# Decay-weighted graph aggregation: mask bytes stored plane by plane, two LayerNorm steps on ScalarE, new order in the head

### What does this kernel compute?

```python
def reference(x, adj, weight, bias):              # x 4096x64 f32, adj 4096x4096 f32 of 0 and 1
    m = mean(x, -1); v = var(x, -1)
    h = maximum((x - m) / sqrt(v + 1e-5), 0.0)
    support = h @ weight                          # weight 64x64
    mask = (adj != 0)
    rank = cumsum(mask, axis=1)
    deg = rank[:, -1:]
    k = minimum(deg, 100.0)
    pos = rank - (deg - k)
    w = mask * where(pos > 0, 0.5 ** (k - pos), 0.0)
    return x + w @ support + bias
```

### Which lines change?

The mask bytes of a tile were in the order of its columns. They are now stored in planes: a plane holds one pair of neighbouring columns of every run of 16 (or 8), and the planes follow each other. `mask` therefore reads adj_b in pairs of bf16 that lie one run apart and writes contiguously; the tree's additions take whole halves of contiguous words; `column` addresses the weights of TensorE in the new order. The two means and the variance are computed by ScalarE instead of VectorE, all additions of bias are two instead of four, the weight is loaded on the SP queue behind x instead of on ScalarE's, the head's operations stand in a new order on VectorE, ScalarE and TensorE, and STARTS, LAGS and the slots of `mask` and the tree change.

```diff
--- before.py
+++ after.py
@@ -51,8 +51,8 @@
 
     MARKS = [1, 1, 1, 2, 2, 0, 2, 2, 0, 2, 2, 0, 2, 2, 0, 0, 0, 0]
 
-    STARTS = [0, 5, 6, 14, 23, 27, 34, 40, 46, 51, 57, 63, 68, 74, 80, 85, 91, 97]
-    LAGS = [7, 5, 8, 11, 11, 10, 11, 10, 10, 11, 11, 12, 12, 12, 11, 11, 10, 9]
+    STARTS = [0, 5, 6, 14, 23, 27, 34, 40, 45, 51, 57, 63, 68, 74, 80, 85, 91, 97]
+    LAGS = [7, 4, 10, 9, 9, 9, 10, 8, 9, 9, 8, 12, 11, 11, 11, 10, 9, 8]
 
     SIGNED = {}
     PIECES = 8
@@ -143,6 +143,9 @@
         sq_ready = sem("sq_ready")
         sq_sum_ready = sem("sq_sum_ready")
         ln_step = sem("ln_step")
+        var_ready = sem("var_ready")
+        rough_ready = sem("rough_ready")
+        rstd_ready = sem("rstd_ready")
         std_ready = sem("std_ready")
         h_turned = sem("h_turned")
         h_t_ready = sem("h_t_ready")
@@ -186,6 +189,15 @@
         def spread(tensor, f):
             return per_row(tensor, f).unsqueeze(3).to_broadcast([P, RUNS, T // RUNS // 2, D])
 
+        RUNS_OF = [CHAINS[UNIT_OF[n]] * P for n in range(NT)]
+        def planes_of(n):
+            return masks[:, (n + SHIFT) % RING, :].rearrange("q (j r e) -> q j r e", r=RUNS_OF[n], e=2)
+        def in_planes(tensor, n):
+            return tensor.rearrange("q (r j e) -> q j r e", r=RUNS_OF[n], e=2)
         def plain(u):
 
             return slice(MARKS[u] * CHAINS[u] * P, SIZES[u] * CHAINS[u] * P)
@@ -199,6 +211,9 @@
         @block.sync
         def _(sp):
             sp.dma_start(half_of(x_sb, 0), half_of(x.rearrange("(p t) d -> p t d", t=T), 0)).then_inc(x_loaded[0], 16)
+            sp.wait_ge(w2_zeroed, 2)
+            sp.dma_start(w2[0:D, 0:D], weight).then_inc(weight_loaded, 16)
+            sp.dma_start(w2[D:2 * D, D:2 * D], weight).then_inc(weight_loaded, 16)
             for u in range(NU):
                 sp.wait_ge(rows_done[u % ACCS], u // ACCS + 1)
                 rows = slice(FIRST[u], FIRST[u] + SIZES[u])
@@ -234,19 +249,23 @@
         @block.scalar
         def _(act):
             act.dma_start(half_of(x_sb, 1), half_of(x.rearrange("(p t) d -> p t d", t=T), 1)).then_inc(x_loaded[1], 16)
-            act.wait_ge(w2_zeroed, 2)
-            act.dma_start(w2[0:D, 0:D], weight).then_inc(weight_loaded, 16)
-            act.dma_start(w2[D:2 * D, D:2 * D], weight).then_inc(weight_loaded, 16)
             act.dma_start(bias_b[:, :], bias.rearrange("(a d) -> a d", a=1).to_broadcast([P, D]))\
                .then_inc(bias_loaded, 16)
+            act.wait_ge(w2_zeroed, 1)
             nc.scalar.activation(warm[:, :], warm[:, :], ACT.Sqrt)
 
             def square(f):
                 act.wait_ge(cen_ready[f], 1)
                 nc.scalar.activation(half_of(sq, f), half_of(cen, f), ACT.Square).then_inc(sq_ready, 1)
 
+            def means(f):
+                act.wait_ge(sum_ready, f + 1)
+                nc.scalar.activation(per_row(mean, f), per_row(row_sum, f), ACT.Copy, scale=1.0 / D).then_inc(mean_ready, 1)
             def root():
-                act.wait_ge(ln_step, 1)
+                act.wait_ge(sq_sum_ready, 2)
+                nc.scalar.activation(var_eps[:, :], sq_sum[:, :], ACT.Copy, scale=1.0 / D, bias=EPS).then_inc(var_ready, 1)
+                act.wait_ge(var_ready, 1)
                 nc.scalar.activation(std[:, :], var_eps[:, :], ACT.Sqrt).then_inc(std_ready, 1)
 
             def turn_h(i):
@@ -269,8 +288,8 @@
                 if n >= RING:
                     u = UNIT_OF[n - RING]
                     act.wait_ge(chain_ready[u % FLIGHT], taken_until(u) + TAKEN[u])
-                at = slice(j * N // PIECES, (j + 1) * N // PIECES)
-                nc.scalar.activation(masks[:, (n + SHIFT) % RING, at].bitcast(i8), adj_b[:, n % LOADS, at],
+                runs = slice(j * RUNS_OF[n] // PIECES, (j + 1) * RUNS_OF[n] // PIECES)
+                nc.scalar.activation(planes_of(n).bitcast(i8)[:, :, runs, :], in_planes(adj_b[:, n % LOADS, :], n)[:, :, runs, :],
                                      ACT.Sign).then_inc(signs_ready, 1)
 
             def weigh(u, b):
@@ -289,13 +308,15 @@
                 nc.scalar.activation(powers[:, c, b, cols].bitcast(i16), chain[c][:, cols], ACT.Relu,
                                      bias=(MAX_NEIGH + 1) * STEP).then_inc(powers_ready[c], 1)
 
+            means(0)
+            means(1)
             square(0)
+            square(1)
             turn_h(0)
             turn_h(1)
-            square(1)
+            root()
             turn_h(2)
             turn_h(3)
-            root()
             for g in range(SLOTS):
                 for c in range(FLIGHT):
                     for u in range(c, NU, FLIGHT):
@@ -304,11 +325,10 @@
                 for n in SIGNED:
                     if 0 <= g - SIGNED[n] < PIECES:
                         signs(n, g - SIGNED[n])
-                if g == 0:
-                    part(1, 0)
                 if g == 1:
                     part(0, 0)
                 if g == 2:
+                    part(1, 0)
                     part(2, 0)
                     part(3, 0)
                 if g == 3:
@@ -329,6 +349,7 @@
         def _(dve):
 
             def mask(n):
                 if n in SIGNED:
 
                     dve.wait_ge(signs_ready, PIECES * (1 + sum(m < n for m in SIGNED)))
@@ -339,42 +360,40 @@
                 if n >= RING:
                     u = UNIT_OF[n - RING]
                     dve.wait_ge(chain_ready[u % FLIGHT], taken_until(u) + TAKEN[u])
-                nc.vector.tensor_scalar(masks[:, (n + SHIFT) % RING, :], adj_b[:, n % LOADS, :], 0.0, 1.0,
+                nc.vector.tensor_scalar(planes_of(n), in_planes(adj_b[:, n % LOADS, :], n), 0.0, 1.0,
                                         ALU.not_equal, ALU.mult).then_inc(mask_ready, 1)
 
-            def halve(u, ins, outs, length, done):
-                at = ins.rearrange("q (c t) -> q c t", t=2 * length)
-                return nc.vector.tensor_tensor(outs, at[:, :, 0:length],
-                                               at[:, :, length:2 * length], ALU.add).then_inc(done, 1)
+            def halve(u, ins, outs, done):
+                h = outs.shape[2]
+                return nc.vector.tensor_tensor(outs, ins[:, :, 0:h], ins[:, :, h:2 * h], ALU.add).then_inc(done, 1)
+            def words(room, u, planes):
+                k, w = SIZES[u], planes * CHAINS[u] * P
+                return room[:, 0:k * w].rearrange("q (k w) -> q k w", k=k)
 
             def halve_1(u):
                 n, k = FIRST[u], SIZES[u]
                 at = (n + SHIFT) % RING
                 dve.wait_ge(mask_ready, n + k)
-                halve(u, masks[:, at:at + k, :].rearrange("q k n -> q (k n)").bitcast(u16),
-                      part1[:, 0:k * N // 4].rearrange("q (c t) -> q c t", t=STEPS[u] // 4), STEPS[u] // 4, halved)
+                halve(u, masks[:, at:at + k, :].bitcast(u16), words(part1, u, STEPS[u] // 4), halved)
 
             def halve_2(u):
 
                 if CHAINS[u] == 4:
                     return
-                k = SIZES[u]
                 dve.wait_ge(halved, halved_until(u) + 1)
-                halve(u, part1[:, 0:k * N // 4], part2[:, 0:k * N // 8].rearrange("q (c t) -> q c t", t=STEPS[u] // 8),
-                      STEPS[u] // 8, halved)
+                halve(u, words(part1, u, 4), words(part2, u, 2), halved)
 
             def halve_3(u):
-                k, h = SIZES[u], CHAINS[u]
                 dve.wait_ge(halved, halved_until(u + 1))
                 if u == 0:
                     dve.wait_ge(rests_ready, 2)
                 if u >= SUMS:
                     dve.wait_ge(later_ready, FIRST[u - SUMS + 1])
-                at = (part2[:, 0:k * N // 8] if h == 2 else part1[:, 0:k * N // 4])\
-                    .rearrange("q (k c t) -> q k c t", k=k, t=2)
-                nc.vector.tensor_tensor(runs_of(sums, sums_4, u)[:, :, 0:h * P], at[:, :, :, 0], at[:, :, :, 1],
-                                        ALU.add).then_inc(sums_ready, 1)
+                halve(u, words(part2 if CHAINS[u] == 2 else part1, u, 2),
+                      runs_of(sums, sums_4, u)[:, :, 0:CHAINS[u] * P], sums_ready)
 
             def scan(u, k):
 
@@ -408,7 +427,7 @@
 
             def add_low(u):
                 dve.wait_ge(acc_ready[u % ACCS], u // ACCS + 1)
-                dve.wait_ge(xb_ready, 4 * (FIRST[u] + SIZES[u] - 1) // T + 1)
+                dve.wait_ge(xb_ready, 1 + (FIRST[u] + SIZES[u] > T // 4))
                 nc.vector.tensor_tensor(sum_a[:, u % ACCS, 0:SIZES[u], :], parts_of(u)[:, :, 2, :], rows_of(u),
                                         ALU.add).then_inc(low_added[u % ACCS], 1)
 
@@ -426,11 +445,6 @@
                 dve.wait_ge(x_loaded[f], 16)
                 nc.vector.reduce_sum(per_row(row_sum, f), half_of(x_sb, f), AX.X).then_inc(sum_ready, 1)
 
-            def means(f):
-                dve.wait_ge(sum_ready, f + 1)
-                nc.vector.tensor_scalar(per_row(mean, f), per_row(row_sum, f), 1.0 / D, None,
```

(72 more changed lines are left out.)

### What does the profiler show before the change?

One profiled execution on the slowest core, in us unless ns is written; L12 is line 12 of the kernel. 1 busy time (PEld: TensorE's weight loads), 2 busy tenths in 40 slices (PEclk: granted clock), 3 DMA queues, 4 the chain that ended last, 5 costly groups with the idle time before them and its releaser, 6 DMA issues.

```text
span 222.5 us, 6397 instructions
## 1 busy us (share of the span) xinstructions
PE 202.5 (91%) x2740; PEld 195.6 (88%) x2740; DVE 203.0 (91%) x244; ACT 161.7 (73%) x300; POOL 28.9 (13%) x52
## 2 busy tenths in 40 slices
PE   0367599999999999999999999999999999999994
PEld 0267368999898999999999999999999999999993
DVE  1989989999979999999997999999999998997973
ACT  2331787688687888777787878878887989998710
POOL 8700010221011004002200000300000000000000
PEclk9999769999999999999999999999999999999999
DMA  6999999999999999999999999999980000000001
GB/s 203 186 210 212 214 212 215 215 216 213 215 215 214 216 216 214 215 219 214 218 214 218 215 216 215 218 219 215 218 169 13 3 15 0 15 3 12 15 15 31
DMA packets 8587, 36.12 MB, mean 162 GB/s; under 512 B 1648, under 2 KB 4464, under 8 KB 4464
## 3 DMA queue, kind: packets, MB, share of 16 engines
q0 software_dynamic: 4608, 33.56, 72.7%
q1 hardware_dynamic: 3120, 1.57, 2.9%
q10 hardware_dynamic: 832, 0.59, 0.9%
HBM read 68.22 MB, written 1.05 MB: 311 GB/s over the span
## 4 chain that ended last, share of the span: by engine, by line
PE 84%; DMA 7%; ACT 4%; DVE 3%; POOL 1%; issue 1%; POOLq 0%
PE acc L610 38%; PE chain L603 28%; PE chain L601 16%; DMA adj_b<-in_adj 7%; ACT powers L289 4%; PE chain L589 2%; DVE masks L342 1%; PE acc L572 1%; DVE later L385 1%; DVE part L348 0%; DVE acc L468 0%; POOL adj_b L215 0%; ACT support L263 0%; DVE sum_a L412 0%; DVE sum_b L417 0%
## 5 line engine op out<-in xcount | busy, mean ns | idle before, releaser
L289 ACT ACTIVATE powers<-chain 128x512 int16<-128x512 f32 (+1 forms) x279 | 149.8, 572 | 34.4 <-PE chain L603 34.2
L610 PE MATMUL acc<-support,powers 128*128 128x192 bf16 x1024 | 162.6, 246 | 1.3 <-ACT powers L289 1.1
L603 PE MATMUL chain<-diag_own,masks 128*128 128x128 bf16 x608 | 114.3, 230 | 0.0
L601 PE MATMUL chain<-diag_past,masks 128*128 128x128 bf16 x568 | 109.3, 225 | 3.4 <-ACT powers L289 2.7
L610 PEld LDWEIGHTS acc<-support,powers 128*128 128x128 bf16 x1024 | 99.9, 102 | 3.4 <-issue 2.8
L601 PEld LDWEIGHTS chain<-diag_past,masks 128*128 128x128 fp8e3 x568 | 80.4, 146 | 6.8 <-ACT powers L289 6.8
L603 PEld LDWEIGHTS chain<-diag_own,masks 128*128 128x128 fp8e3 x608 | 85.4, 147 | 0.3 <-issue 0.2
L342 DVE TENSOR_SCALAR masks<-adj_b 128x4096 uint8<-128x4096 bf16 x32 | 72.9, 2281 | 3.5 <-DMA adj_b<-in_adj 3.5
L603 PE MATMUL chain<-diag_step,masks 128*128 128x128 bf16 x416 | 60.1, 221 | 0.0
L603 PEld LDWEIGHTS chain<-diag_step,masks 128*128 128x128 fp8e3 x416 | 54.9, 145 | 0.0
L215 POOL DMA_DIRECT2D adj_b<-in_adj x32 | 24.4, 766 | 111.8 <-DVE masks L342 111.3
(11 more groups left out here) (47 smaller groups left out, 62.7 us busy)
## 6 DMA issues: line engine op xcount, KB each, us to landing
adj_b<-in_adj POOLq DMA_DIRECT2D x32, 1024.0 KB, 34.6
out<-x_sb SPq DMA_DIRECT2D x14, 64.0 KB, 2.2
x_sb<-in_x SPq DMA_DIRECT2D x1, 512.0 KB, 3.9
x_sb<-in_x ACTq DMA_DIRECT2D x1, 512.0 KB, 5.2
out<-x_sb SPq DMA_DIRECT2D x4, 32.0 KB, 9.4
w<-in_L_gnn_weight ACTq DMA_DIRECT2D x2, 16.0 KB, 9.7
bias_b<-in_L_gnn_bias ACTq DMA_DIRECT2D x1, 32.0 KB, 15.1
```

The lines of the kernel that those rows point to most:

```text
L289: nc.scalar.activation(powers[:, c, b, cols].bitcast(i16), chain[c][:, cols], ACT.Relu, bias=(MAX_NEIGH + 1) * STEP).then_inc(powers_ready ...
L601: nc.tensor.matmul(chain[c][:, at:at + P], column(n, t + 1), diag_past[:, :], start=False, stop=False, skip_group_check=True)
L603: return nc.tensor.matmul(chain[c][:, at:at + P], column(n, t), diag_own[:, :] if marked else diag_step[:, :], start=False, stop=True, ski ...
L610: return nc.tensor.matmul(acc[u % ACCS][:, k * 3 * D:(k + 1) * 3 * D], powers[:, u % FLIGHT, s + 1 if k < MARKS[u] else s, at:at + P], sup ...
```

### How long did it take before?

| | |
|---|---|
| time, median of 3 runs | 224.29 us (223.89 to 224.78) |
| time of the profiled execution | 224.81 us |
| its span | 222.5 us |
| TensorE busy | 202.5 us (91%) |
| VectorE busy | 203.0 us (91%) |
| ScalarE busy | 161.7 us (73%) |
| TensorE's share of the chain that ended last | 84% |

### What happened to the run time?

The kernel now needs 2.5% less time.

| | before | after |
|---|---|---|
| time, median | 224.45 us (223.89 to 224.78, 4 runs) | 218.75 us (218.29 to 219.09, 4 runs) |
| ratio | | 0.9749, 95% interval 0.9723 to 0.9776 |
| span of the profiled execution | 222.5 us | 216.5 us |

The kernel became 5.7 us faster. The forecast was 221.8 us with a range of 218.5 to 225.0: the direction came true, and the gain is more than twice the 2.5 us that were expected.

The account below looks back on a forecast made before the run. The prediction took a full TensorE, with VectorE nearly full, to bound the middle, and a chain over VectorE the head. From 224.3 us it subtracted 1.3 (head), 0.7 (end) and 0.5 (middle): 221.8 us, range 218.5 to 225.0.

Parts of the forecast that it names:

- The order of matmuls does not change, so about 68 ns for each stay: Middle stretch: TensorE, busy 40.0 of 40 us with 590 matmuls, keeps about 68 ns per matmul and gives back little.
- the middle: Middle stretch, where TensorE and VectorE are nearly full: gains 0.5 us from a less loaded VectorE.
- The last addition falls to 0.42 us and frees 4.3 us, off the path: Tree's last addition on VectorE: contiguous words cut 688 ns to about 0.42 us, freeing 4.3 us that does not set the end.
- The mask keeps its 2.28 us though it reads pairs 32 bytes apart: VectorE's mask: it still handles pairs, so its 2.28 us was expected to stay.
- The rival: VectorE's mask at half rate: 32 masks cost 68 us more, time near 285 us; slower by over 0.5% had chance 0.14.
- The head gives 1.3 us: Head: deviation ahead of the second mask brings first scale and ScalarE's first parts some 1.3 us earlier, at about 21.1 us.
- One slot less at the end gives 0.7 us: End: new lags take out one slot while most of its work stays, counted as 0.7 us.

### Why the gain was twice the forecast

**The main cause is TensorE's load of the mask weights.** A count takes 128 single bytes per partition from a mask tile. In the old order they lay 32 bytes apart, in the new one 4 (8 in the first and the last unit), and the load fell from a median of 144 ns to 98 (113 at 8 bytes). With only these addresses changed in the kernel before, the time fell from 223.84 to 219.68 us. With only these put back in the kernel after, it rose to 224.28, which gives up the whole gain. With the bytes taken 16 apart in the kernel before, the load took 145 ns and the kernel 223.61 us. The Trainium skill, "SBUF — State Buffer", section "Specifications (TRN2)", states that SBUF has lines of 16 bytes, that full bandwidth needs at least two hits per line, and that each crossing to a new line costs a penalty. This case agrees at both ends: 98 ns at 4 bytes, 145 at 16 and 144 at 32. At 8 bytes, with two hits per line, it measured 113 ns, so not quite the shortest load.

**"The order of matmuls does not change, so about 68 ns for each stay."** This is the step that failed. It took the pace of a full TensorE for a floor, because the list of matmuls stayed the same, and counted 0.5 us for the middle, all of it from VectorE. But the change also altered where each matmul's weights come from. The page before had the warning in it: a load of 128x128 weights took 147 ns from the mask bytes and 102 from the contiguous powers. Loads and matmuls overlap (from 120 to 160 us matmuls are busy 40.0 and loads 39.9 of 40 us in the kernel before), so the 46 ns do not show in full. Where two counts stand between two products, 9 ns of them do (203 ns from product to product before, 194 after), and between 80 and 180 us TensorE made 1524 matmuls instead of 1470.

**"The last addition falls to 0.42 us and frees 4.3 us, off the path."** The size was right (421 ns after 688), though the two rows named for it, 688 and 687 ns, do not give it alone: the additions that make 2048 and 1024 words, 1226 and 687 ns in the same trace, do. By itself the relief gave nothing: VectorE's half of the layout alone took 223.74 us beside 223.84. On top of TensorE's new addresses it gave 1.0 us (219.68 to 218.66). With the addresses alone TensorE waited 1.1 us at 93 us and 0.5 us at 160 us for VectorE's scans, and with the whole layout neither wait is there. Whether work is off the path was judged in the kernel before; the change itself moved the path.

**"The mask keeps its 2.28 us though it reads pairs 32 bytes apart."** Right, 2281 ns in both kernels. The rival, in which VectorE falls to half its rate there and the time goes to 285 us, did not happen. Its sum was not closed either: 68 us more on 224.3 would be 292, and how much of it VectorE's idle time would have taken up was not worked out.

**"The head gives 1.3 us."** It gave nothing in the end. The layout alone, with the old head and the old slots, takes 218.66 us and the whole change 218.75. Its first step was already too large: the first scaled block was to start at 21.1 us instead of 22.4 and started at 21.72, and ScalarE's first part of support at 22.44 instead of 23.12, so 0.7 us earlier. The deviation was moved ahead of the second mask, but the scaling still stands behind that mask, which ran from 18.81 for 2.27 us. The counts do start earlier. ScalarE's first activation of counts, in the kernel with the layout alone and then in the kernel after (timeline of ScalarE):

```profile
24.36 0.59 ACT L297 ACTIVATE powers<-chain 128x512 int16<-128x512 f32 x1
```

```profile
20.57 0.60 ACT L308 ACTIVATE powers<-chain 128x512 int16<-128x512 f32 x1 [4.46 <-PE chain L609]
22.44 0.60 ACT L282 ACTIVATE support<-acc 128x512 bf16<-128x512 f32 x1 [1.28 <-DVE acc L477]
22.94 0.59 ACT L308 ACTIVATE powers<-chain 128x512 int16<-128x512 f32 x1
```

The lead of 3.8 us is 2.7 us at the second activation (22.94 beside 25.68), since ScalarE waits for the first scaled block, 0.6 us at the sixth entry of this kind in the timeline (31.47 beside 32.02) and 0.4 us at the eleventh (38.73 beside 39.10). Between 24 and 32 us TensorE's granted clock was 0.57 of full speed in the kernel after, so most of it at 1.2 GHz, and 0.79 in the kernel with the layout alone. In the trace before, counts in a row there start every 0.11 us at the low clock and every 0.06 us at the high one. Up to 40 us TensorE made 206 matmuls in the kernel after and 198 with the layout alone, but 211 in the kernel with TensorE's addresses alone, which has the old head too and whose profiled execution kept the full clock. That the low clock takes part of the lead is read from these traces; no run held the clock up to show how much.

**"One slot less at the end gives 0.7 us."** With the old slots put back in the kernel after the time was 218.79 us beside 218.75: nothing. What was taken from the end was a slot of the list, and its matmuls stayed. TensorE's last stretch of products alone fell from 80 in 6.62 us to 68 in 5.62, but between 40 and 80 us it made 561 matmuls with the new slots and 575 with the old.

So the sum had the right sign for a small part of the reasons. Of its 2.5 us, head and slots (2.0 us) came to nothing, and the middle, entered with 0.5 us, gave the 5.3 us that the layout alone gives. That the measured 218.75 us lies inside the range of 218.5 to 225.0, at its lower end, is luck: no term of the sum led there.

### What carries over to other kernels?

When an engine is full, ask of a change not only whether it alters the list of instructions but also whether it alters the addresses that they read: compare the duration of the same operation from different tiles (here 147 and 102 ns for weights of one size). A layout chosen for one engine has to be costed on every engine that reads the tile. And when the engine that sets the pace becomes faster, look again at work that was off the path, since its saving may start to pay only then; an earlier start is worth only what is left of it where the steady pace begins.

### What did the runs show of the hardware?

- TensorE's load of 128 columns of fp8 weights took 98 ns with bytes 4 apart, 113 with bytes 8 apart and 145 with bytes 16 or 32 apart. Two such loads between two products cost 9 ns of visible time for each group (203 ns before, 194 after, medians between 80 and 180 us). A single one between two products cost nothing visible (138 ns from product to product in both kernels). Nine counts in a row between two products took 647 ns before and 585 after.
- VectorE's mask (4096 bf16 to bytes) took 2281 ns both from contiguous input and from pairs 32 bytes apart. Reading strided pairs cost it nothing, where reading strided single bytes cost TensorE's load 46 ns.
- With the new head the granted clock, taken over the whole execution, was below 1.0 in all 14 runs of the two kernels timed with parts of the change undone (0.982 to 0.992). Beside them the kernel before had the full clock in 14 of 32 runs. The new head is not the only way to it: with the old head and the new layout all 4 runs were below 1.0 as well (0.992 to 0.998), while with TensorE's new addresses alone 3 of 4 had the full clock. What exactly triggers the low clock was not tried.
